# Attention scores of two head groups issued together, alternating between 32-row groups and PSUM banks

**Profiler page.** How to read it: one execution, slowest core, us unless ns; L and a number is a source line. 1 busy time by engine, 2 the same in 40 slices (tenths; PEclk the granted TensorE clock), 3 DMA queues, 4 the chain that set the end, 5 groups by cost and what they waited for, 6 DMA issues and landing times.

```text
span 3653.5 us, 99726 instructions
## 1 busy us (share of the span) xinstructions
PE 3304.3 (90%) x32000; PEld 2332.6 (64%) x32000; DVE 3188.9 (87%) x12483; ACT 2036.5 (56%) x7179; POOL 1468.5 (40%) x1679
## 2 busy tenths in 40 slices
PE   5999999999999999999999999999999999999997
PEld 3666666666666666666666666666666666666665
DVE  7888888888888888888888888888888888888886
ACT  2555555555555555555555555555555555555555
POOL 1443444344344434443444344334434443443343
PEclk9999999999999999999999999999999999999998
DMA  2000000000000000000000000000000000000000
GB/s 100 20 15 15 17 18 15 15 18 18 15 15 20 15 15 15 20 15 15 17 18 15 15 20 15 15 15 20 15 15 17 18 15 15 20 15 15 15 20 10
DMA packets 61775, 67.40 MB, mean 18 GB/s; under 512 B 7216, under 2 KB 61744, under 8 KB 61744
## 3 DMA queue, kind: packets, MB, share of 16 engines
q1 hardware_dynamic: 61024, 67.00, 5.7%
q10 hardware_dynamic: 720, 0.01, 0.0%
HBM read 41.83 MB, written 25.17 MB: 18 GB/s over the span
## 4 chain that ended last, share of the span: by engine, by line
PE 44%; issue 17%; DVE 14%; POOL 14%; ACT 10%; ACTq 0%; DVEq 0%; POOLq 0%; DMA 0%; SPq 0%
PE bank L1036 8%; POOL pT_lo L368 8%; PE bank L1037 8%; PE bank L1038 8%; PE bank L1097 7%; PE bank L1044 5%; POOL rstd L355 5%; PE bank L1072 5%; DVE h_nat L629 4%; DVE row L741 4%; ACT pT L505 4%; DVE h_nat L750 2%; ACT pT_hi L503 2%; ACT prob L468 2%; PE bank L1124 1%
## 5 line engine op out<-in xcount | busy, mean ns | idle before, releaser
L1036 PE MATMUL bank<-wd_hi,hT_hi 128*128 128x384 f16 x2304 | 767.7, 333 | 13.5 <-DVE wd_lo L605 11.8
L1037 PE MATMUL bank<-wd_lo,hT_hi 128*128 128x384 f16 x2304 | 766.9, 333 | 0.0
L1038 PE MATMUL bank<-wd_hi,hT_lo 128*128 128x384 f16 x2304 | 764.5, 332 | 0.0
L361 POOL TENSOR_TENSOR self_val<-self_raw,bd 128x384 f32<-128x384 f32 x256 | 256.1, 1000 | 1067.1 <-ACT self_raw L487 1067.1
L355 POOL TENSOR_TENSOR rstd<-var,half_neg 128x1 f32<-128x1 f32 x512 | 331.2, 647 | 761.8 <-DVE var L730 388.3
L453 ACT ACTIVATE hT_hi<-bank 128x384 f16<-128x384 f32 x384 | 188.6, 491 | 543.9 <-PE bank L1044 543.8
L368 POOL TENSOR_TENSOR pT_lo<-pT,pT_hi 128x512 f16<-128x512 f32 x384 | 449.5, 1171 | 67.4 <-ACT pT L505 56.7
L468 ACT ACTIVATE prob<-score_neg,top_neg 128x128 f32<-128x128 f32 x1536 | 473.8, 391 | 0.0
L788 DVE CUSTOM_DVE_ANT_0 score_neg<-bank,adj_s,scl 128x128 f32<-128x128 f32 x1536 | 447.5, 346 | 14.6 <-issue 2.4
L479 ACT ACTIVATE score_junk<-score_neg 128x128 f32<-128x128 f32 x1536 | 453.8, 304 | 2.4 <-DVE top_neg L788 2.4
L1044 PE MATMUL bank<-ident,h_nat 128*128 128x128 f32 x1152 | 203.6, 286 | 235.7 <-DVE h_nat L750 182.6
(11 more groups left out here) (154 smaller groups left out, 9729.7 us busy)
## 6 DMA issues: line engine op xcount, KB each, us to landing
x_in<-in_x SPq DMA_DIRECT2D x128, 192.0 KB, 2.4
out<-out_sb SPq DMA_DIRECT2D x128, 192.0 KB, 1.9
adj_in<-in_adj SPq DMA_DIRECT2D x128, 64.0 KB, 2.0
wd_raw<-in_w_digcn SPq DMA_DIRECT2D x6, 576.0 KB, 8.2
wm_raw<-in_w_mha SPq DMA_DIRECT2D x4, 576.0 KB, 10.9
bd<-in_b_digcn SPq DMA_DIRECT2D x6, 192.0 KB, 8.5
lnw<-in_ln_w SPq DMA_DIRECT2D x2, 192.0 KB, 8.1
lnb<-in_ln_b SPq DMA_DIRECT2D x2, 192.0 KB, 8.1
```

Of the source, the lines that this page charges most:

```text
L361: pool.tensor_tensor(self_val[l][:, :], self_raw[l][:, :], bd[:, l, SELF, :], ALU.add).then_inc(self_made[l], 1)
L1036: pe.matmul(out_ap, a_hi, b_hi, start=first, stop=False)
L1037: pe.matmul(out_ap, a_hi, b_lo, start=False, stop=False)
L1038: return pe.matmul(out_ap, a_lo, b_hi, start=False, stop=last)
```

**Timings so far.**

| | before |
|---|---|
| median of 3 runs | 3653.33 us (3649.05 to 3655.39) |
| profiled execution, its span | 3655.22 us, 3653.5 us |
| mean granted TensorE clock | 0.983 |
| TensorE matmul busy (PE) | 3304.3 us, 90% |
| weight load busy (PEld) | 2332.6 us, 64% |
| VectorE busy (DVE) | 3188.9 us, 87% |
| ScalarE busy (ACT) | 2036.5 us, 56% |
| GpSimd busy (POOL) | 1468.5 us, 40% |
| the chain that ended last | PE 44%, issue 17%, DVE 14%, POOL 14%, ACT 10% |
| VectorE's reads of the scores (L788) | 1536 operations, 447.5 us, 346 ns each |

**Task.**

```python
h = relu(layernorm(x))
for layer in (0, 1):
    a = softmax(h @ h.T / sqrt(384)) * adj
    attn = a / (a.sum(-1) + 1e-10)
    ctx = (attn * upper) @ (h @ wl.T + bl) + diag(attn) * (h @ ws.T + bs) \
        + (attn * lower) @ (h @ wr.T + br)
    h = relu(layernorm(ctx) * g + beta)
x = x + h
h = relu(layernorm(x))
q, k, v = h @ Wq.T, h @ Wk.T, h @ Wv.T + bv        # 12 heads of 32
a = q @ k.T * 384 ** -0.5 + adj                    # for each head
a = softmax(where(all(a == 0, -1), -inf, a))
x = x + (nan_to_num(a) @ v) @ Wo.T + bo
```

**Change tried.**

`TOGETHER` becomes 2. On TensorE, the first `head_scores` of a step makes the products of groups 0 and 1, the alternation being the innermost loop, and the second makes those of groups 2 and 3. The second stands where group 3 stood, behind the transposes of the next graph and the self product of layer 1, and keeps both waits. `s_done` counts pairs. VectorE's and ScalarE's programs keep their order.

```diff
--- before.py
+++ after.py
@@ -93,7 +93,7 @@
     SCALE = float(D) ** -0.5
     assert S == 128 and D == C * 128 and W3 == 3 and L == 2 and HD == 32 and B % 2 == 0
     LEFT, SELF, RIGHT = 0, 1, 2
-    TOGETHER = 1
+    TOGETHER = 2
     WV, WO = 2, 3
 
     with ExitStack() as ctx:
@@ -1221,12 +1221,11 @@
                         pe.wait_ge(val_made[0][0], t.done())
                     else:
                         pe.wait_ge(val_made[1][1], g1.done())
-                    head_scores(0, g1)
                     if g2.exists():
                         pe.wait_ge(pT_copied, g2.at(C, 3))
                     elif t.exists():
                         pe.wait_ge(val_made[0][1], t.done())
-                    head_scores(1, g1)
+                    head_scores(0, g1)
                 if t.exists():
                     if g1.exists():
                         pe.wait_ge(exp_done[1], g1.done())
@@ -1254,21 +1253,19 @@
                     else:
                         pe.wait_ge(self_copied[0], t.done())
                     transpose_attn(1, t)
+                if nxt.exists():
+                    pe.wait_ge(val_made[1][0], t.done())
+                    transposes(0, ln0_step[3], nxt)
+                if t.exists():
+                    pe.wait_ge(sides_made[1], t.done())
+                    node_values(1, SELF, t)
                 if g1.exists():
                     if t.exists():
                         pe.wait_ge(hT_lo_made[1], t.done())
                     else:
                         pe.wait_ge(ctx_step[1][0], g1.done())
+                    pe.wait_ge(score_made, g1.at(R, 2))
                     head_scores(2, g1)
-                if nxt.exists():
-                    pe.wait_ge(val_made[1][0], t.done())
-                    transposes(0, ln0_step[3], nxt)
-                if t.exists():
-                    pe.wait_ge(sides_made[1], t.done())
-                    node_values(1, SELF, t)
-                if g1.exists():
-                    pe.wait_ge(score_made, g1.at(R, 2))
-                    head_scores(3, g1)
                 if t.exists():
                     if g1.exists():
                         pe.wait_ge(score_made, g1.at(R, 3))
```

More of the change, by code:

```diff
@@ L1269, in step @@
                 if g1.exists():
+                    if t.exists():
+                        pe.wait_ge(hT_lo_made[1], t.done())
+                    else:
+                        pe.wait_ge(ctx_step[1][0], g1.done())
                     pe.wait_ge(score_made, g1.at(R, 2))
-                    head_scores(3, g1)
+                    head_scores(2, g1)
                 if t.exists():
```

**Outcome.** Change in run time: +2.8%.

The kernel with the change takes 3753.55 us (3751.97 to 3754.91), the kernel before 3653.01 us (the median of four executions, the three of the first table and one more): ratio 1.0276, 95% interval 1.0258 to 1.0294. That is 100.5 us more.

What follows compares the result with a forecast made beforehand. VectorE, working in program order, was taken to set the pace late in each step; a delay of 0.6 to 0.7 us less about 0.1 us absorbed left 0.55 us a graph, times 128 about 70 us: 3653 + 70 = 3723, predicted 3720 us, range 3675 to 3765.

Steps and rivals of the forecast that it cites:

- The late place makes VectorE wait and holds back the weighted sum: Late in each step: VectorE idles 1.4 us before group 2; weighted sum starts near 18.15 instead of 17.59; 0.6 to 0.7 us later.
- The gain of the first pair reaches VectorE only as 0.1 us: Groups 0 and 1: of about 0.3 us saved, VectorE gets only the short wait before the right-hand values, some 0.1 us.
- About 0.1 us is absorbed in a wait for the next graph's scores: Behind the late weighted sum: about 0.1 us of the 0.6 to 0.7 us delay disappears in that wait.
- the predicted 0.55 us a graph: Whole step: net loss left after absorption, 0.55 us a graph, times 128 about 70 us.
- The route given for a faster end: TensorE's saved 0.8 us a graph carries, VectorE's stall only eats slack: 0.2 us a graph back, 3628 us; chance faster 0.11.
- fewer collisions with GpSimd: Part of the faster ending: port collisions with GpSimd fall away, within the 0.2 us a graph given back.

**Why the prediction was right on the place of group 2, and off in three terms.**

The main cause of the measured 100.5 us is the place of head group 2, whose products now stand behind the self product of layer 1, and not the alternation. With group 2 moved alone, without alternation, the kernel takes 3823.3 us, 169 us more than before; with the first pair alternating alone it takes 3581.4 us, 73 us less; with both pairs alternating but the second at the early place (group 3 in another bank, and so early as well) it takes 3572.6 us. The change is the sum of a loss of about 170 us and a gain of about 70 us, the clock's part included. In a step at full clock the place costs 0.74 us and the alternation gives back 0.32 us.

- **The late place makes VectorE wait and holds back the weighted sum: right.** The prediction had VectorE idle for 1.4 us ahead of group 2; the trace has 1.46 us. It had the end of VectorE's chain at some 1820.0 us of the timeline, where the sum was reached at 1819.29 us before, so some 0.7 us later; the stretch from the right-hand values to the weighted context grew by 0.71 us. It had the weighted sum of the graph convolution held back by 0.56 us, with VectorE's own chain ending last; TensorE waits 1.00 us for VectorE in every step, and the context follows the start of the sum by 1.70 us in both kernels, so the sum is 0.71 us late as well and both paths end together.
- **The gain of the first pair reaches VectorE only as 0.1 us: mis-sized.** It is 0.31 us. The prediction credited only one short wait, ahead of the right-hand values, with 0.1 us. This wait alone gave 0.22 us: these values started 2.93 us behind the second layer's maximum before and start 2.71 us behind it now. The maximum too came earlier, 0.27 us behind the last score operation instead of 0.35 us; before, it waited for TensorE's graph scores, which end at 1811.15 us where it starts at 1811.18 us, and the timeline prints no wait for that. So the 0.29 us that TensorE saves between the first product and the graph scores came through whole.
- **About 0.1 us is absorbed in a wait for the next graph's scores: did not happen.** That wait is 0.20 us before and 0.19 us after, since TensorE, which ends it, is late by as much. At full clock the step so grew by 0.71 - 0.31 = 0.40 us and not by 0.55 us.
- **The clock was not in the sum: the largest miss.** The page of the kernel before showed a mean granted clock of 0.983, and the sum has no term for it. In some steps the granted clock drops to half (1.2 GHz) for some 3.4 us, about 1.5 us after TensorE's 1.4 us wait for the first layer's normalised output. That wait is the same before and after, but the drop comes 27 times before and 55 times after. With that wait filled with products that nobody reads, the drops fell to 4 and 3, the changed kernel took 3660.6 us and the one before 3605.9 us; they differ by 54.7 us, so 46 of the 100.5 us go with the half clock. The drops that were left all came in the last 40 us of the kernel.

So the predicted 0.55 us a graph were 0.42 at full clock and about 0.36 more from the clock, and the two errors worked against each other: 3720 us forecast, 3753.6 us measured. That the time still lay in the range, 11 us from its upper end of 3765 us, was partly luck, as a term of 46 us was missing from the sum. The route given for a faster end, that the work saved on TensorE carries, is real in part (73 us with the first pair alone, half of it through fewer drops) but smaller than what the place costs, and its reason did not hold: VectorE's idle time did not only eat slack. That fewer collisions with GpSimd helped isn't shown.

Why the drops come more often in one kernel than in another isn't settled. It doesn't follow TensorE's idle time: filling its new 1.0 us wait left 56 drops; moving group 2 without alternation, with more products and less idle time than in the change (TensorE's new wait is 0.7 us), gave 69. Nor the wait alone: with the first pair alternating alone the wait in front is as before (182.6 us in total in both) and there were 6 drops. All kernels side by side, with the drops behind 150 us:

| kernel | time | step at full clock | drops |
|---|---|---|---|
| before | 3653.0 us | 27.63 us | 27 |
| first pair alternating alone | 3581.4 us | 27.34 us | 6 |
| both pairs alternating, the second early | 3572.6 us | 26.70 us | 50 |
| group 2 late, no alternation | 3823.3 us | 28.37 us | 69 |
| the change | 3753.6 us | 28.05 us | 55 |
| the change, new 1.0 us wait filled | 3754.2 us | 28.04 us | 56 |
| the change, 1.4 us wait filled | 3660.6 us | 27.99 us | 4 |
| before, 1.4 us wait filled | 3605.9 us | 27.57 us | 3 |

What a drop costs can be estimated from this table: take 127 times the difference in the step at full clock off the difference in time to the kernel before, and what is left is 1.6 to 1.8 us for each drop more or less, in all seven. That is half of the 3.4 us that one lasts. The Trainium skill's page "TensorE: Matmul & The Clock Gate", Part 1, says that the window over which the clock gate judges runs free of the kernel. That fits a drop that starts at one place of a step but only in some steps, and a count that hangs on the step's length, but it is not shown: no run here changed the step's length alone.

**What to carry to other kernels.**

Products on different 32-row groups that alternate took half the time here (two every 56 ns instead of one), and pay where the next engine follows them closely; but don't move an input that an in-order engine takes next behind a product that waits for that same engine. If it is a bank that forbids the early place, look for a free one first: with group 3 in a free bank and both pairs early the changed kernel was 181 us faster, though only 9 us faster than with the first pair alone. In a periodic kernel look at the steps where the clock falls as well as at a typical one, and compare two versions with the wait ahead of the fall filled, to see what the order of the work costs by itself.

**What was not expected of the hardware.**

- The granted clock falls behind a wait of 1.4 us in a TensorE that is busy 90% of the span before and 86% after, in every fifth or sixth step before, and every second or third after.
- Seven products whose result nobody reads, 1.1 us of them in each step, put into that wait, made the kernel before faster by 47 us (3653.35 to 3605.89). In another wait of 1.0 us six such products did nothing (3754.22 against 3753.55 us).
